# A recommender's interaction tower: three product slots of a step split in place of four, its small steps moved, and XQ loaded by chunk

## The edit

A split slot (layer 1, second half) becomes whole when its u is 0, so a step has three split slots and seven whole ones. `x_main` moves from behind layer 0's second slot of step q-2 to slot 9 of that step, and `z0_out` with the spread of h from slot 9 of step q-2 to slot 3 of step q-1. `z1_out`, the layer-2 work and the direct sum move to slots 6 and 7, and `PX` of four chunks from slot 2 to slot 8. `XQ` and `XQrot` are loaded 32 rows at a time, each chunk with a wait for its own rows only. At the start the across-row loads of chunks 0 and 1 get a semaphore each, and chunk 1 is written to the scratch by ScalarE's queue alone, so that SyncE's queue no longer waits for the gathers of chunk 1 ahead of its loads of chunk 0.

```diff
 W0_TILES, W1_TILES, W2_TILES = 4, 16, QUAD
-W1_SPLIT = W1_TILES // 2
+W1_SPLIT = W1_TILES // 2 + 2
...
     kind, u, half = entry
-    return "split" if kind == "L1" and half == 1 else "whole"
+    return "split" if kind == "L1" and half == 1 and u >= 1 else "whole"
...
 LOW_BACK = 2
-AT_Z1, AT_Z0 = 3, 9
-AT_H1LO, AT_DIRECT = 5, 6
-AT_V = 6
-
-Z2_PRODUCT, Z2_SUM, Z2_OUT = (1, 0), (1, 0), (1, 4)
+AT_Z0, AT_Z1 = 3, 6
+AT_H1LO, AT_DIRECT = 7, 7
+AT_V = 7
+AT_X_MAIN = 9
+
+Z2_PRODUCT, Z2_SUM, Z2_OUT = (1, 3), (1, 5), (1, 6)
 WARM_UP = 10
...
 XS_LATE = {0: [4, 5], 1: [7]}
-XQ_AT = {1: 0, 5: 2, 9: 3}
-XQ_LATE = {1: 1}
+XQ_AT = {1: [0, 1, 2, 3, 4, 5], 2: [6, 7], 4: [8], 5: [9], 6: [10, 11], 7: [12], 8: [13], 9: [14], 10: [15]}
...
-TO_HID1, TO_HID2, TO_Y = [(13, 6), (13, 8), (14, 1), (14, 2)], (15, 3), (15, 5)
-HID1_OUT, HID2_OUT, Y_OUT = {(13, 9): (0, 1), (14, 7): (2, 3)}, (15, 6), (15, 7)
+TO_HID1, TO_HID2, TO_Y = [(13, 9), (14, 1), (14, 2), (14, 3)], (15, 3), (15, 5)
+HID1_OUT, HID2_OUT, Y_OUT = {(14, 3): (0, 1), (14, 7): (2, 3)}, (15, 6), (15, 7)
 MLP_BLOCKS = [(0, 3 * QUAD * SB), (3 * QUAD * SB, B)]
...
-def quad_rows(xs, k, first):
-
-    return bass.AP(tensor=xs.tensor, offset=xs.offset + (2 * F * QUAD * k + first) * T,
-                   ap=[[2 * F * T, QUAD], [T, F], [1, T]])
-
-
 def scratch_rows(xs, q, n):
...
-PX_AT = {(0, 5): 2, (1, 5): 3, **{(QUAD * k - AHEAD, 2): QUAD - 1 + k for k in range(1, NK)}}
+PX_AT = {(0, 6): 2, (1, 6): 3, **{(QUAD * k - AHEAD, 8): QUAD - 1 + k for k in range(1, NK)}}
...
         W0f, W1f = sb("W0f", [128, W0_TILES, 128]), sb("W1f", [128, W1_TILES, 128])
-        W1hi, W1lo = sb("W1hi", [128, W1_SPLIT, 128], F32R), sb("W1lo", [128, W1_SPLIT, 128], F32R)
+        split_tiles = W1_TILES - W1_SPLIT
+        W1hi, W1lo = sb("W1hi", [128, split_tiles, 128], F32R), sb("W1lo", [128, split_tiles, 128], F32R)
         W2hi, W2lo = sb("W2hi", [128, W2_TILES, 128], F32R), sb("W2lo", [128, W2_TILES, 128], F32R)
...
         early_loaded = [sem(f"early_loaded{r}") for r in range(X_RING)]
-        across_loaded = sem("across_loaded")
+        across_loaded = [sem(f"across_loaded{q}") for q in range(AHEAD)]
         late_loaded = [sem(f"late_loaded{r}") for r in range(X_RING)]
...
                 sp.wait_ge(*written(q))
-                sp.dma_start(xrot[:, q % X_RING, ROT // 2, :], windows(xs, q, SHIFT0[ROT // 2], 1)).then_inc(across_loaded, 16)
+                sp.dma_start(xrot[:, q % X_RING, ROT // 2, :], windows(xs, q, SHIFT0[ROT // 2], 1)).then_inc(across_loaded[q], 16)
...
-            def load_xq(k):
-
+            def load_xq(q):
+
+                k, c = divmod(q, QUAD)
+                rows = slice(F * c, F * c + F)
                 if k >= XQ_RING:
                     sp.wait_ge(q_done, k - XQ_RING + 1)
-                for c in range(QUAD):
-                    sp.wait_ge(*written(QUAD * k + c))
-                sp.dma_start(XQ[:, k % XQ_RING, :], quad_rows(xs, k, 0)).then_inc(xq_loaded[k % XQ_RING], 16)
+                sp.wait_ge(*written(q))
+                sp.dma_start(XQ[rows, k % XQ_RING, :], xs[q, 0:F, :]).then_inc(xq_loaded[k % XQ_RING], 16)
                 if k >= 1:
...
                         sp.wait_ge(px_made, QUAD + k - 1)
-                    sp.dma_start(XQrot[:, :], quad_rows(xs, k, F // 2)).then_inc(xqrot_loaded, 16)
+                    sp.dma_start(XQrot[rows, :], xs[q, F // 2:F // 2 + F, :]).then_inc(xqrot_loaded, 16)
...
             sp.dma_start(ids_t[:, :], ids).then_inc(idx_loaded, 16)
-            for q in range(AHEAD):
-                write_scratch(sp, q, range(REP // 2))
+            write_scratch(sp, 0, range(REP // 2))
             for q in range(AHEAD):
...
                     write_scratch(sp, c, range(REP))
-                if q in XQ_AT:
-                    load_xq(XQ_AT[q])
+                for c in XQ_AT.get(q, []):
+                    load_xq(c)
                 if q + X_RING < NQ:
...
                     write_scratch(sp, c, range(REP))
-                if q in XQ_LATE:
-                    load_xq(XQ_LATE[q])
                 if q + X_RING < NQ:
...
                     if x.q < AHEAD:
-                        dve.wait_ge(across_loaded, 16 * AHEAD)
+                        dve.wait_ge(across_loaded[x.q], 16)
                 if x.kind == "L1":
...
                     if unit < AHEAD:
-                        dve.wait_ge(across_loaded, 16 * AHEAD)
+                        dve.wait_ge(across_loaded[unit], 16)
                     else:
...
                     k = unit - QUAD + 1
-                    dve.wait_ge(xqrot_loaded, 16 * k)
-                    dve.wait_ge(xq_loaded[k % XQ_RING], turn(k, XQ_RING))
+                    dve.wait_ge(xqrot_loaded, 16 * QUAD * k)
+                    dve.wait_ge(xq_loaded[k % XQ_RING], QUAD * turn(k, XQ_RING))
                     one, other = XQ[:, k % XQ_RING, :], XQrot[:, :]
...
                 dve.wait_ge(v_done, QUAD * (k + 1))
-                dve.wait_ge(xq_loaded[k % XQ_RING], turn(k, XQ_RING))
+                dve.wait_ge(xq_loaded[k % XQ_RING], QUAD * turn(k, XQ_RING))
                 nc.vector.tensor_tensor(Qp[:, :], pV[:, k % 2, :], XQ[:, k % XQ_RING, :], ALU.mult).then_inc(q_done, 1)
...
             nc.scalar.copy(W0xhi[:, :, :], w0x_sum[:, :, :]).then_inc(w_hi, 1)
-            for q in range(AHEAD):
-                write_scratch(act, q, range(REP // 2, REP))
+            write_scratch(act, 0, range(REP // 2, REP))
+            write_scratch(act, 1, range(REP))
             act.wait_ge(w1f_loaded, 16)
...
                         px_high(PX_AT[q, x.at])
+                    if 1 <= q < NQ - 1 and x.at == AT_Z0:
+                        z0_out(q + 1)
+                        spread_h(q + 1)
                     if q >= 1 and x.at == AT_Z1:
                         z1_out(q - 1)
-                    if q + AHEAD < NQ and x.at == AT_Z0:
-                        z0_out(q + AHEAD)
-                        spread_h(q + AHEAD)
                     if q >= QUAD and (q % QUAD, x.at) == Z2_OUT:
...
                 else:
-                    first = W1_SPLIT * x.half + 2 * x.u
+                    first = W1_TILES // 2 * x.half + 2 * x.u
                     acc, full_w = pz1[:, x.q % 2, :], W1f[:, first:first + 2, :]
-                    hi_w, lo_w = W1hi[:, 2 * x.u:2 * x.u + 2, :], W1lo[:, 2 * x.u:2 * x.u + 2, :]
+                    split = slice(first - W1_SPLIT, first - W1_SPLIT + 2)
                     opens, closes = (x.u, x.half) == (0, 0), x is last_of("L1", x.q)
...
                         pe.wait_ge(w_lo, 2)
+                    hi_w, lo_w = W1hi[:, split, :], W1lo[:, split, :]
                     pe.wait_ge(hi_ready, x.part)
...
                     main(x)
-                    if x.kind == "L0" and x.u == 1:
-                        x_main(x.q)
+                    if q + AHEAD < NQ and x.at == AT_X_MAIN:
+                        x_main(q + AHEAD)
                     if q >= 1 and x.at == AT_V:
```

## The computation

```python
e = stack([tbl_f[ids[:, f]] for f in range(32)], axis=1)          # (2048, 32, 32)
def _cin(x, Ws, bs):
    B, F, D = x.shape
    h = x
    directs = []
    for i, (W, b) in enumerate(zip(Ws, bs)):                      # O = 128, 128, 1
        O = W.shape[0]
        H = h.shape[1]                                            # 32, 64, 64
        z = jnp.einsum('bhd,bmd,ohm->bod', h, x, W.reshape(O, H, F))
        z = jax.nn.relu(z + b[None, :, None])
        if i < n_layers - 1:
            half = O // 2
            h, direct = (z[:, :half, :], z[:, half:, :])
        else:
            direct = z
        directs.append(direct)
    return jnp.sum(jnp.concatenate(directs, axis=1), axis=-1)     # (2048, 129)
h = jnp.concatenate([_cin(e, ...), dense_ctx], axis=1)            # 145 wide
h = jnp.maximum(h @ W_top1 + b_top1, 0.0)                         # 512
h = jnp.maximum(h @ W_top2 + b_top2, 0.0)                         # 256
y = h @ W_top3
```

## Baseline

| what | value |
|---|---|
| time, median of 3 runs | 376.96 us (376.5 to 377.53) |
| time of the profiled execution | 375.77 us |
| its span, slowest core (core 5) | 373.9 us |
| spans of the 8 cores | 365.1 to 373.9 us |
| TensorE (PE) matmul busy | 320.2 us (86%) |
| VectorE (DVE) busy | 293.0 us (78%) |
| ScalarE (ACT) busy | 134.7 us (36%) |
| GpSimd (POOL) busy | 100.3 us (27%) |
| chain that ended last | PE 37%, DVE 20%, DMA 15%, issue 13%, POOL 5% |

### One profiled run, no edit

How to read it: one execution, slowest core, us unless ns; L and a number is a source line. 1 busy time by engine, 2 the same in 40 slices (tenths; PEclk the granted TensorE clock), 3 DMA queues, 4 the chain that set the end, 5 groups by cost and what they waited for, 6 DMA issues and landing times.

```text
span 373.9 us, 3065 instructions; the slowest of 8 cores (365.1 to 373.9 us)
## 1 busy us (share of the span) xinstructions
PE 320.2 (86%) x962; PEld 177.6 (48%) x962; DVE 293.0 (78%) x284; ACT 134.7 (36%) x181; POOL 100.3 (27%) x68
## 2 busy tenths in 40 slices
PE   2906729998179999999999999999999999999980
PEld 1402315554045555565455556554646564667550
DVE  2002649997099999999999999999999999699210
ACT  1010222443043443536161626262535262535220
POOL 2726218854034454695353000000000000000000
PEclk9976679999769999999999999999999999999965
DMA  6489566675643755669474725780837310300000
GB/s 183 113 213 299 167 222 187 176 142 108 189 154 105 257 146 215 200 151 261 129 200 188 229 103 188 220 273 14 288 120 205 122 48 0 59 1 0 0 0 0
DMA packets 23120, 54.92 MB, mean 147 GB/s; under 512 B 5150, under 2 KB 10928, under 8 KB 19136
## 3 DMA queue, kind: packets, MB, share of 16 engines
q1 hardware_dynamic: 15184, 42.76, 36.5%
q10 hardware_dynamic: 5872, 10.92, 10.5%
q0 software_dynamic: 2048, 1.05, 2.4%
HBM read 44.23 MB, written 2.10 MB: 124 GB/s over the span
## 4 chain that ended last, share of the span: by engine, by line
PE 37%; DVE 20%; DMA 15%; issue 13%; POOL 5%; ACT 4%; SPq 2%; ACTq 1%; DVEq 0%; POOLq 0%
PE pz L700 18%; DVE P L426 11%; DMA XQrot<-x_scratch 6%; DVE Plo L436 5%; POOL XG L393 5%; PE pz L695 4%; PE pz L691 3%; PE pz L692 3%; DMA hrep<-hT_rows 3%; DMA XG<-in_table,ids_t 2%; DMA w0x<-in_w0x 2%; DMA x_scratch<-XG 2%; DVE h L464 1%; SPq L269 1%; PE pz L709 1%
## 5 line engine op out<-in xcount | busy, mean ns | idle before, releaser
L426 DVE TENSOR_TENSOR P<-xrot,hrep 128x1024 f32<-128x1024 f32 x128 | 152.5, 1219 | 6.6 <-DMA hrep<-hT_rows 6.1
L700 PE MATMUL pz<-P,W1f 128*128 128x512 f32 x256 | 124.9, 611 | 7.4 <-DVE P L426 7.4
L393 POOL DMA_INDIRECT XG<-in_table,ids_t x64 | 100.1, 1565 | 103.1 <-DVE P L426 88.3
L555 ACT CAST Phi<-P 128x1024 fp32r<-128x1024 f32 x64 | 66.8, 1047 | 125.3 <-DVE P L426 118.0
L436 DVE TENSOR_TENSOR Plo<-P,Phi 128x1024 fp32r<-128x1024 f32 x64 | 78.0, 1219 | 4.8 <-ACT Phi L555 4.8
L691 PE MATMUL pz<-Phi,W1lo 128*128 128x512 f32 x128 | 74.5, 582 | 0.0
L700 PEld LDWEIGHTS pz<-P,W1f 128*128 128x128 f32 x256 | 48.3, 193 | 54.1 <-issue 47.8
L700 PE MATMUL pz<-P,W0f 128*128 128x512 f32 x128 | 64.9, 635 | 9.2 <-DVE P L426 9.2
L695 PE MATMUL pz<-Plo,W1hi 128*128 128x512 f32 x128 | 42.0, 410 | 14.9 <-DVE Plo L436 14.7
L426 DVE TENSOR_TENSOR P<-xrot,xrep 128x1024 f32<-128x1024 f32 x32 | 38.8, 1218 | 16.8 <-DMA xrot<-x_scratch 16.8
L692 PE MATMUL pz<-Phi,W1hi 128*128 128x512 f32 x128 | 50.6, 396 | 0.0
(11 more groups left out here) (63 smaller groups left out, 144.9 us busy)
## 6 DMA issues: line engine op xcount, KB each, us to landing
xrot<-x_scratch SPq DMA_DIRECT2D x30, 1024.0 KB, 8.2
hrep<-hT_rows ACTq DMA_DIRECT2D x32, 256.0 KB
xrep<-x_scratch SPq DMA_DIRECT2D x16, 256.0 KB
x_scratch<-XG SPq DMA_DIRECT2D x60, 32.0 KB
xrot<-x_scratch SPq DMA_DIRECT2D x2, 768.0 KB
W1f<-in_w ACTq DMA_DIRECT2D x1, 1024.0 KB
XG<-in_table,ids_t POOLq DMA_INDIRECT x64
XQ<-x_scratch SPq DMA_DIRECT2D x4, 256.0 KB
```

The lines of the kernel that those rows point to most:

```text
L393: nc.gpsimd.indirect_dma_start(XG[:, q % XG_RING, D * g:D * g + D], None, table, bass.IndirectOffsetOnAxis(ap=idx[:, n:n + 1], axis=0)).th ...
L426: nc.vector.tensor_tensor(P[:, ring % P_RING, :, :], pair, other.unsqueeze(1).broadcast_to([128, 2, T]), ALU.mult).then_inc(made, 1)
L555: nc.scalar.copy(Phi[:, (x.part - 1) % PART_RING, :, :], whole).then_inc(hi_ready, 1)
L700: last = nc.tensor.matmul(acc, full_w[:, t, :], P[:, (x.n - 1) % P_RING, t, :], start=opens and t == 0, stop=closes and t == 1)
```

## On the chip

The edit saved 4.4% of the run time.

The changed kernel takes 359.74 us (median of 4 runs, 359.33 to 360.13), against 376.73 us before in the same comparison: a ratio of 0.9557, with a 95% interval from 0.9517 to 0.9597. That is 17.0 us less, in the stated range of 359 to 372 us but near its low end.

What follows compares the result with a forecast made beforehand. The prediction took VectorE and TensorE as tied in the steady steps, and loads as the bound at the start and in step 2. Its terms, +2 - 9 - 5 = -12 us, gave 365 us, range 359 to 372.

Steps and rivals of the forecast that it cites:

- The start: Chunk 0's start: PX no longer needs chunk 1's rows, and the spread h lands earlier by most of 7.07 us: -5 us.
- Step 2: In step 2, VectorE's wait of 10.82 us for XQrot goes but for 1 to 2 us: -9 us.
- The steady steps: Over about 14 steps, TensorE's added time costs +4 us and VectorE's former extras give back about 2: +2 us.
- the old step of 17.37 us belonged to both engines: Steady steps before the change: VectorE and TensorE are tied, the chain passing the same matmul every 17.37 us.
- VectorE's extra work in some steps: Every fourth step: TensorE no longer waits for VectorE's PX, its low part and Qp, giving back about 2 us.
- TensorE now sets the step: Steady steps: VectorE loses about 1.2 us, TensorE gains 0.33 us and so sets the step, +4 us over about 14.
- TensorE's price of a whole slot in place of a split one: Each steady step: a whole slot costs TensorE 1.72 us, a split one 1.39, so 0.33 us more.
- The other side: Each step: VectorE waits 1 to 2 us for ScalarE's later z1, cancelling the loads' gain: 379 us; slower given 0.05.

## Afterwards

### Why the prediction was right in the time and off in its terms

The forecast was 365 us and the time 359.74. It added a gain at the start and one in step 2 and took off a small loss in the steady steps. All three had the right sign. The gain at the start was larger than forecast, the one in step 2 as large or up to 2 us larger, and the engine that was to set the steady step was the wrong one.

**Main cause.** Two loads no longer hold up the work that starts each chunk. At the start PX of chunk 0 waited 7.07 us for rows that came last with chunk 1's; it no longer does, so h of chunk 0 is made and spread sooner, while VectorE waits for chunk 1's rows behind it. In step 2 PX stands six slots later, and VectorE's wait of 10.82 us for XQrot is gone. Up to the first layer-1 product the changed kernel is ahead by 8.3 us (median over cores), up to step 3 by 17.9, and the time fell by 17.0. The steady steps gave nothing.

**The start, forecast at -5 us, measured at -6.6 to -9.4.** This term was too small. The forecast let PX of chunk 0 follow its two products, which it left at 27.23 us, and took 5 of the 7.07 us because the DMA engines are crowded there. The products themselves came 2.63 us sooner too, at 24.60, because chunk 0's first load was issued at 15.87 in place of 18.38 us; that part was not in the sum. So PX came 9.78 us sooner (26.88 for 36.66), ScalarE's h 7.8 us sooner (32.38 for 40.16), and the first layer-1 product 9.4 us sooner (42.86 for 52.28), as the wait for the spread h fell from 6.15 to 0.76 us. Not all of the wait left: 7.29 us for chunk 1's rows now stand behind PX. And a new wait of 3.84 us for chunk 2's rows in step 0 took 2.8 us of the gain back on that core. With the old order of the writes and the shared semaphore put back, the kernel took 366.4 us, 6.6 more; the two were not tried apart. The Trainium skill ("DMA: Bandwidth & Descriptors", "Anatomy of one DMA — SWDGE (gpsimd) path") says that a DMA's semaphore wait is served by the sequencer that issues it, before dispatch. The queue's rows agree with it: ahead of chunk 0's first load stand four writes over 4.31 us before, for two chunks, and two over 0.79 us after.

**Step 2, forecast at -9 us, measured at -9 to -11.** The wait of 10.82 us for XQrot went whole, where 1 to 2 us were kept back. The forecast gave loading by chunk and the later PX together as the reason. The runs divide them. With the loads put back to four chunks at once and PX left at slot 8, the kernel took 363.2 us (+3.5), and PX waited for nothing on seven of eight cores (5.72 us on the eighth). With PX put back to slot 2 and the loads left by chunk it took 373.6 us (+13.9), and steps 2, 6 and 10 were longer by 9 to 12 us together, with waits for XQrot such as 2.40 and 2.98 us. Six slots of other work, from 4.6 us into the step to 16.4, are what hides the load; the forecast counted them as 9 us. The later `x_main` and the later activation that makes h are what permit that move, as both need PX. They weren't moved alone in the kernel before, so that part is read from the order of the code and not from a run.

**The steady steps, forecast at +2 us, measured at +0.6 to +1.6 between steps 3 and 13.** The size came near, but not by the mechanism of the forecast, so that is luck. The forecast said that the old step of 17.37 us belonged to both engines, that TensorE would set the new one with 0.33 us more, and that VectorE's extra work in some steps would no longer count. The step that failed is "TensorE now sets the step". VectorE had lost a subtraction of 1.14 us, but the z1 activations, moved behind ScalarE's rounding of slot 6, made it wait 1.32 us in each step: 16.2 + 1.3 = 17.5 us, against TensorE's own 17.52. So in a plain step the two are tied, and where VectorE has extra work it still sets the step: 18.14 and 18.74 us, which were 17.92 and 18.53 before. Two runs show it from both sides. A fourth split slot put back lengthened the step by 1.14 us, to 18.67, and the kernel to 373.9 us, which TensorE alone would not do. With the z1 activations one slot earlier VectorE's plain step fell to 16.19 us while TensorE stayed at 17.52, and the kernel gained 4.4 us. There TensorE does set the step, and four steps take 70.95 us, against 71.94 in the changed kernel and 71.19 (17.37 + 17.37 + 17.92 + 18.53) before: had the mechanism of the forecast been at work, this term would have been a small gain and no loss.

TensorE's price of a whole slot in place of a split one, 0.33 us, was right, and the base that it was added to was not. A plain step of the kernel before, core 5 (start and end, length; busy us of PE, PEld, DVE, ACT and POOL with their counts; granted clock; DMA share and GB/s), and `x_main` of two following steps of the kernel with the fourth split slot put back, core 0, in a stretch in which TensorE catches up and waits for nothing:

```profile
276.23:293.59 17.36, 17.36 (x53) 9.58 (x52) 17.30 (x17) 7.51 (x9) 0.00 (x0) 1.00 0.54 171
```

```profile
277.46 0.39 PE L704 MATMUL pz<-PXlo,W0xhi 32*128 32x512 f32 x1
...
294.66 0.39 PE L704 MATMUL pz<-PXlo,W0xhi 32*128 32x512 f32 x1
```

TensorE's own step with four split slots is 294.66 - 277.46 = 17.20 us, so one whole slot more costs it 17.52 - 17.20 = 0.32. The 17.36 us of the step before are VectorE's, which is busy for 17.30 of them; TensorE counts as busy for all of them though it had some 0.17 to spare, by the pace of the other kernel.

That a whole slot costs more at all is seen in the rows: two float32 matmuls take 1.72 us, 0.86 each. One in fp32r takes 0.23, the distance of two starts (changed kernel, core 0):

```profile
263.56 0.40 PE L686 MATMUL pz<-Phi,W1hi 128*128 128x512 f32 x1
263.79 0.39 PE L685 MATMUL pz<-Phi,W1lo 128*128 128x512 f32 x1
```

The Trainium skill ("FP8 and Floating Point Precision", "TensorE Precision Notes") says that true FP32 takes four passes through the array, and the ratio of 3.7 is near it.

**The other side.** The way to a slower kernel was named as waits of 1 to 2 us a step for ScalarE's z1 work. They came, at 1.32 us, but they took the place of the subtraction that had left. With four split slots they do cost: that kernel, 373.9 us, kept only 2 to 3 us of the whole gain. And three split slots without the other moves gave 376.05 us, a ratio of 0.9959. Neither half of the change is worth much alone: the move hides the loads and costs VectorE 1.3 us a step, and the third split slot less pays for it. That holds for this place of the z1 activations. Four split slots with those activations one slot earlier were not run; an estimate from the measured steps is 16.19 + 1.14 = 17.33 us for VectorE and 17.20 for TensorE, so most of the gain might be had with four split slots kept.

### What to carry to other kernels

When a consumer waits for the last of several loads, look first at how many slots of unrelated work can be put ahead of it: here taking six slots away again cost 13.9 us, and loading in large pieces 3.5. Where a wait can't be removed, put it behind the work that starts the longest chain: at the start of this kernel 7 us of waiting remained, and the move still gave 6.6 us or more. Where two engines are nearly tied, taking work from one gives little by itself, but it makes room for waits that another useful move brings. A load that the first result needs should not stand in its queue behind a wait for the data of the second.

### What the runs showed of the hardware

TensorE's granted clock fell after a wait of under 2 us. TensorE's timeline of the changed kernel with the fourth split slot put back, core 0, between two steps:

```profile
269.47 0.73 PE L689 MATMUL pz<-Plo,W1hi 128*128 128x512 f32 x2 [1.95 <-DVE Plo L429]
270.04 3.54 PE L694 MATMUL pz<-P,W0f 128*128 128x512 f32 x4
```

After 1.95 us without work, four float32 instructions that take 1.88 us elsewhere take 3.54 us: they ran for most of the time at the lower of the two clock levels, 1.2 GHz. Stretches of the same core (start and end, length; busy us of PE, PEld, DVE, ACT and POOL with their counts; granted clock; DMA share and GB/s), first the one with these instructions, then the two steps around it:

```profile
270.10:273.60 3.50, 3.50 (x6) 1.44 (x5) 3.50 (x4) 1.74 (x2) 0.00 (x0) 0.51 0.51 171
...
251.80:270.46 18.66, 16.51 (x50) 9.00 (x49) 17.25 (x17) 7.08 (x9) 0.00 (x0) 0.99 0.42 155
270.46:289.13 18.67, 18.67 (x53) 10.18 (x52) 17.27 (x17) 7.50 (x9) 0.00 (x0) 0.92 0.47 159
```

The step at the lower clock has TensorE busy for all of its 18.67 us and is no longer than the one before, in which TensorE was busy for 16.51: VectorE set both, and TensorE spent its slack in the slower clock. The clock doesn't fall each time. Four steps earlier on this core TensorE is busy for as little, and it stays at 1.00:

```profile
175.28:193.95 18.67, 16.50 (x50) 8.92 (x49) 17.27 (x17) 7.12 (x9) 17.45 (x5) 1.00 0.65 200
193.95:212.62 18.67, 17.48 (x53) 9.58 (x52) 17.27 (x17) 7.50 (x9) 0.94 (x1) 1.00 0.58 171
```

So a TensorE that counts as busy throughout is not proof that it is the limit; the granted clock beside it has to be read too. In the changed kernel the stretch of step 12 has a granted clock of 1.00. And a full clock isn't proof either: in the kernel before, TensorE counts as busy for all of a step of 17.36 us at a clock of 1.00, and its own pace with four split slots is 17.20.
